# A graph layer on one core: loads of x and clearing taken off ScalarE's queue, and messages evicted ahead of the running sum

## The edit

Before, ScalarE's queue issued the three large loads of x (after steps 0, 1 and 9) and cleared ten tiles of space after each of steps 0 to 8. Now SyncE's queue, in the preparation, loads tiles 4 to 65 of x and clears 30 tiles of space, and loads tiles 66 to 97 in pieces of four in steps 1 to 9; ScalarE clears seven tiles a step. And in ScalarE's program `msg_copy` of batch t stands ahead of `sum_copy` of batch t+1.

```diff
+CLEARED = 30
@@ prepare, sync
             sp.wait_ge(consts_ready, CONSTS)
+            for i, (t0, t1) in enumerate(((2 * EARLY, 16), (16, NT - LISTS))):
+                sp.dma_start(base[:, t0:t1, :], x[t0 * P:t1 * P, :].rearrange("(t p) d -> p t d", p=P)
+                             ).then_inc(kit.x_loaded[1 + i], 16)
+            for h in range(0, CLEARED, 15):
+                clear_space(sp, kit, 0, h, 15, FLOOR, MAIN * P - FLOOR)
             clear_space(sp, kit, 0, NT - 1, 1, 0, 2 * P, kit.tail_cleared[0])
@@ spread, sync
+                    if k == 0 and j == 1 and bt == 3:
+                        sp.dma_start(base[:, NT - 4:NT - 1, :], tile_rows(kit.x, NT - 4, 3, P)).then_inc(kit.x_step, 16)
+                    if k == 0 and j == 2 and bt == 3:
+                        sp.wait_ge(kit.x_step, 16 * (q - 1))
+                        hold(kit, sp)
+                        sp.dma_start(base[:, bass.ds(4 * q + (NT - LISTS - 8), 4), :],
+                                     tile_rows(kit.x, 4 * q + (NT - LISTS - 8), 4, P)).then_inc(kit.x_step, 16)
+                    if k == 0 and j == 9 and bt == 3:
+                        sp.dma_start(base[0:kit.LAST, NT - 1, :], kit.x[N - kit.LAST:N, :]).then_inc(kit.x_rest, 16)
...
             load_run(0, 0, 1)
-            for i, (t0, t1) in enumerate(((2 * EARLY, 4 * EARLY), (4 * EARLY, 4 * EARLY + 8))):
-                sp.dma_start(base[:, t0:t1, :], kit.x[t0 * P:t1 * P, :].rearrange("(t p) d -> p t d", p=P)
-                             ).then_inc(kit.x_loaded[1 + i], 16)
@@ spread, vector
-                    if j == 9 and bt == 0:
-                        dve.wait_ge(kit.x_loaded[4], 16)
...
-                    if j == 1 and bt == 3:
-                        dve.wait_ge(kit.x_loaded[3], 16)
                     if j == 10 and bt == 3:
-                        dve.wait_ge(kit.x_loaded[5], 32)
+                        dve.wait_ge(kit.x_step, 16 * 8)
+                        dve.wait_ge(kit.x_rest, 16)
@@ spread, scalar
                 for bt in range(GROUPS_A_STEP):
+                    msg_copy(q, bt)
                     if not (k == PARTS - 1 and j == 25 and bt == 3):
                         part = k if j == 25 and bt == 2 else PARTS if k == 0 and j == 9 and bt == 2 else None
                         sum_copy(q if bt < 3 else q + 1, (bt + 1) % 4, part)
-                    msg_copy(q, bt)
...
                 if k == 0 and j < 9:
-                    clear_space(act, kit, 0, 10 * q, 10, FLOOR, MAIN * P - FLOOR)
+                    clear_space(act, kit, 0, 7 * q + CLEARED, 7, FLOOR, MAIN * P - FLOOR)
                 if k == 0 and j == 9:
-                    clear_space(act, kit, 0, 90, NT - 90, FLOOR, MAIN * P - FLOOR)
+                    clear_space(act, kit, 0, 63 + CLEARED, NT - 63 - CLEARED, FLOOR, MAIN * P - FLOOR)
                     clear_space(act, kit, 0, kit.extra0[0], EXTRA, MAIN * P, P)
...
-                if k == 0 and j in (0, 1, 9):
-                    n = {0: 0, 1: 1, 9: 2}[j]
-                    t0, t1 = ((16, 40), (40, NT - LISTS), (NT - LISTS, NT - 1))[n]
-                    act.dma_start(base[:, t0:t1, :], kit.x[t0 * P:t1 * P, :].rearrange("(t p) d -> p t d", p=P)
-                                  ).then_inc(kit.x_loaded[3 + n], 16)
-                    if n == 2:
-                        act.dma_start(base[0:kit.LAST, NT - 1, :], kit.x[N - kit.LAST:N, :]).then_inc(kit.x_loaded[5], 16)
@@ spread, gpsimd
                 if k == 0 and j == 10:
-                    pool.wait_ge(kit.space_cleared[0], 16 * 11)
+                    pool.wait_ge(kit.space_cleared[0], 16 * 13)
```

More of the change, by code:

```diff
@@ L220, in build @@
                 kit.h_stored = [sem(f"h_stored{i}") for i in range(2)]
-                kit.x_loaded = [sem(f"x_loaded{i}") for i in range(6)]
+                kit.x_loaded = [sem(f"x_loaded{i}") for i in range(3)]
+                kit.x_step = sem("x_step")
+                kit.x_rest = sem("x_rest")
                 kit.last_cleared = sem("last_tile_cleared")
@@ L991, in body @@
                 if k == 0 and j == 10:
-                    pool.wait_ge(kit.space_cleared[0], 16 * 11)
+                    pool.wait_ge(kit.space_cleared[0], 16 * 13)
                 if j == 0 and k > 0:
-                    pool.wait_ge(kit.space_cleared[k % 2], 16 * {1: 14, 2: 12, 3: 15}[k])
+                    pool.wait_ge(kit.space_cleared[k % 2], 16 * {1: 14, 2: 14, 3: 15}[k])
                 if j == 0 and k >= 2:
```

## What the kernel has to compute

```python
x = x + gnn(layernorm(x), W, bias, src, dst, edge_weight)
x = x + ffn(layernorm(x)[None], wr, br, w1, b1, w2, b2)[0]

def gnn(x, W, bias, edge_row, edge_col, edge_val):
    h = x @ W
    msgs = h[edge_col] * edge_val[:, None]
    agg = segment_sum(msgs, edge_row, num_segments=12500)
    return agg + bias
```

## The kernel as it stood

| | |
|---|---|
| median of 3 runs | 2960.9 us (2959.52 to 2969.81) |
| the profiled execution, its own time | 2965.41 us |
| its span | 2963.5 us |
| mean granted TensorE clock | 0.944 |
| TensorE busy | 2514.8 us (85%) |
| VectorE busy | 1893.3 us (64%) |
| ScalarE busy | 1054.9 us (36%) |
| GpSimd busy | 1900.0 us (64%) |
| moved by DMA | 705.15 MB, 238 GB/s |

### Profiler output for the unedited kernel

One profiled execution on the slowest core, in us unless ns is written; L12 is line 12 of the kernel. 1 busy time (PEld: TensorE's weight loads), 2 busy tenths in 40 slices (PEclk: granted clock), 3 DMA queues, 4 the chain that ended last, 5 costly groups with the idle time before them and its releaser, 6 DMA issues. The chain is left out here.

```text
span 2963.5 us, 50997 instructions
## 1 busy us (share of the span) xinstructions
PE 2514.8 (85%) x12659; PEld 2043.0 (69%) x12659; DVE 1893.3 (64%) x4128; ACT 1054.9 (36%) x3300; POOL 1900.0 (64%) x1848
## 2 busy tenths in 40 slices
PE   4677477767899999899999989999997699539997
PEld 3455355555788778688877767888776588429996
DVE  4455366555677666576766656777665599866664
ACT  3455255544333334333333333333333022122221
POOL 1566377677677767777777777777777155542443
PEclk8899799989999999999999999999999899759999
DMA  4988878799999999699999868999996799721222
GB/s 118 290 240 247 217 240 253 236 245 250 282 281 293 279 276 288 214 294 286 277 283 279 265 218 272 294 286 279 278 270 210 246 353 352 279 96 30 42 45 37
DMA packets 313254, 705.15 MB, mean 238 GB/s; under 512 B 45211, under 2 KB 158508, under 8 KB 312858
## 3 DMA queue, kind: packets, MB, share of 16 engines
q1 hardware_dynamic: 159624, 384.69, 45.5%
q0 software_dynamic: 89264, 231.89, 23.1%
q10 hardware_dynamic: 64279, 87.56, 10.3%
HBM read 378.97 MB, written 325.00 MB: 238 GB/s over the span
## 5 line engine op out<-in xcount | busy, mean ns | idle before, releaser
L1005 POOL DMA_INDIRECT space<-msg,put_row x1664 | 1615.2, 971 | 676.7 <-issue 420.4
L867 PE MATMUL msg_ps<-window,pick 128*128 128x256 f32 x3328 | 818.1, 390 | 142.1 <-ACT msg L929 128.9
L867 PEld LDWEIGHTS msg_ps<-window,pick 128*128 128x128 f32 x3328 | 638.0, 194 | 260.3 <-ACT msg L929 137.2
L877 PE MATMUL agg_ps<-held_rows,hot 128*128 128x256 f32 x2940 | 710.8, 388 | 29.1 <-DVE base L735 29.0
L929 ACT ACTIVATE msg<-msg_ps,cur 128x256 f32<-128x256 f32 x1664 | 648.9, 476 | 1.2 <-PE msg_ps L867 1.0
L877 PEld LDWEIGHTS agg_ps<-held_rows,hot 128*128 128x128 f32 x2940 | 538.5, 191 | 99.4 <-DVE base L735 24.2
L910 ACT ACTIVATE before_sum<-rank_ps 128x98 fp32r<-128x98 f32 x416 | 104.5, 251 | 1025.0 <-PE rank_ps L853 985.3
L771 DVE TENSOR_TENSOR found<-rank_ps,home 128x392 f32<-128x392 f32 x416 | 233.7, 562 | 280.8 <-ACT before_sum L910 279.9
L713 DVE TENSOR_TENSOR pick<-rel,known_ps 128x1024 f32<-128x1024 bf16 x208 | 252.7, 1215 | 145.0 <-DMA rel<-rel_rows 140.0
L779 DVE SCALAR_TENSOR_TENSOR put_row<-edges,rank 128x4 int32<-128x4 f32 x416 | 67.8, 163 | 324.0 <-DMA space<-msg,put_row 303.7
L707 DVE TENSOR_TENSOR home<-edges,known_ps 128x392 bf16<-128x392 f32 x416 | 232.0, 558 | 30.5 <-issue 14.2
(11 more groups left out here) (199 smaller groups left out, 2519.7 us busy)
## 6 DMA issues: line engine op xcount, KB each, us to landing
held_rows<-space SPq DMA_DIRECT2D x360, 642.5 KB, 6.7
rel<-rel_rows SPq DMA_DIRECT2D x208, 256.0 KB
window<-h_rows SPq DMA_DIRECT2D x208, 128.0 KB
space<-msg,put_row POOLq DMA_INDIRECT x1664
space<-zero ACTq DMA_DIRECT2D x13, 1799.0 KB, 10.9
more_rows<-space SPq DMA_DIRECT2D x32, 642.5 KB, 6.4
space<-zero ACTq DMA_DIRECT2D x9, 2248.8 KB, 13.7
space<-zero ACTq DMA_DIRECT2D x4, 3598.0 KB, 45.0
```

Source lines behind the costliest of these rows:

```text
L867: last = t_.matmul(msg_ps[half][:, i, :], lhsT=pick[:, g, e0:e0 + P], rhs=window[:, g, :], start=True, stop=True)
L877: last = t_.matmul(agg_ps[ring % 2][:, 0, :], lhsT=hot[:, ring % 2, m, :], rhs=data[:, m, 0:D], start=(m == 0), stop=(m == MAIN - 1))
L1005: pool.indirect_dma_start(out=space[k % 2], out_offset=bass.IndirectOffsetOnAxis(ap=put_row[:, bt, kk:kk + 1], axis=0), in_=msg[:, bt, kk, ...
```

## On the chip

The edit hardly moved the run time (-0.32%).

| | before | after |
|---|---|---|
| median | 2960.9 us (2958.18 to 2969.81, 7 runs) | 2952.74 us (2950.08 to 2957.4, 7 runs) |
| ratio | | 0.9968, 95% interval 0.9956 to 0.998 |
| the profiled execution's span | 2963.5 us | 2953.8 us |

The changed kernel is 0.3% faster, about 9 us.

The account below looks back on a forecast made before the run. GpSimd was taken to set the pace in parts 1 to 3, so only part 0, which also carries the node chain, could move. The terms summed to -57 + 51 = -6 us: 2955 us, range 2922 to 2990.

Parts of the forecast that it names:

- The bound: Parts 1 to 3: GpSimd sets the pace at 1.27 us a scatter, which nothing shortens, so time must move in part 0.
- The stall: Part 0, ScalarE: the 34 us spent issuing the last two loads of x behind the clearing go.
- the final clearing: Step 10: GpSimd waits for the last clearing, no longer hidden by the stall, +6 us.
- The waits for `rel`: Part 0, VectorE: 47 us of waiting for loads that compete with clearing and x, 15 us taken off.
- The wait for x: Part 0: some 8 us of waiting for x go, an estimate.
- The start: Preparation: the first window queues behind 15 MB, 53 us at 281 GB/s, +10 us.
- The order: Part 0, node chain: four message copies ahead of each sum make a pair about 11.1 us, +35 us over 48 pairs.

## Afterwards

### Why the prediction was right in its sum, and wrong in four of its terms

**Main cause.** The 34 us in which ScalarE only issued the last two loads of x are gone, and GpSimd got 8 of them back; a wait of 8 us for tiles 16 to 39 of x is gone too. With the loads of x alone moved the kernel took 0.9947 of the time before (0.9927 to 0.9968), about 16 us less. The new order in ScalarE's program takes part of that back: alone it made the kernel 1.0056 times as long (1.0039 to 1.0073), about 16 us, with x moved and the clearing as before it took the kernel from 0.9947 to 0.9993 (0.9978 to 1.0007), about 14 us, and with all transfers moved from 0.9938 (0.9918 to 0.9958) to 0.9968 and 0.9971, 9 to 10 us. What stays is 2952.7 us against 2960.9 us.

**The bound: right in the main.** The forecast said that GpSimd paces parts 1 to 3 at 1.27 us a scatter, so that only part 0 can move. 1300 to 1700 us held 315 scatters before and 314 after. The pace was read there and isn't kept everywhere: 700 to 1300 us held 457 before and 451 after, where 1.27 us a scatter would give 472. Putting the sum first in part 0 alone gave 0.9937, the same as putting it first everywhere (0.9938), although ScalarE then still waited 688 us for scatters to land.

**The stall: mechanism right, size wrong.** The forecast took off 34 us, and added 6 us for the final clearing, which the stall no longer hides. GpSimd's idle time at that place went from 34.9 us to 26.8 us, because it waits at step 10 for the clearing that goes out at the end of step 9 (1124.4 KB and 3598.0 KB). So the pair of terms is -8 us, not -28 us. It misses by 20 us; the term for the order misses by as much the other way. The clearing's issue looks harmless in the trace, 0.95 us for both; its landing is what GpSimd waits for. The Trainium skill, Perfetto Trace Analysis, in its summary of the profiler window per engine type, says that the row of a DMA issued by hardware shows the issuing and hides the movement of the data; by that rule, the trace agrees: 0.95 us against 26.8 us.

**The waits for `rel`: wrong.** 15 us were taken off because less clearing and fewer loads of x would compete with the loads of `rel`. These waits did fall, but they are not time. From 90 to 690 us VectorE waited 65.9 us before. With x alone moved it waited 70.6 us, with the early clearing too 42.1 us: 28 us less waiting, for 3 us or nothing in the time (0.9947 and 0.9938). The new order cut them more, to 30.1 us by itself, and that kernel was the slowest; with x moved it cut them from 70.6 to 28.2 us, and in the changed kernel they are 21.2 us. That a slower chain asks later, and finds the data there, would explain it; it is argued, and not shown.

**The wait for x: right.** It was put at 8 us and is gone. Together with the stall's 8 us that makes 16, which is what moving x alone measured; by scatters it is 6 more by 200 us and 7 more from 300 to 350 us, with 3 fewer in between. (That trace comes from another chip, on which the kernel before took 2962.9 us.)

**The start: right in kind, too small, and given back.** 15 MB ahead of the first window were to cost 10 us. The first scatter came at 79.1 us instead of 64.5 us, 15 us later, and the early clearing is all of that (62.6 us without it): SyncE issued the first window's load at 66.09 us, against 50.65 us before, as it was issuing the 15 MB until 64.65 us. But by 200 us both kernels had made 87 scatters. Most of the 9 that were missing at 110 us are the wait for x, as moving x alone was 6 ahead by 200 us; the rest is put down here to the 30 tiles that were no longer cleared beside the work, which is argued. In the whole time the early clearing is no loss: 0.9947 without and 0.9938 with it where the sum is first, and 0.9993 without and 0.9968 with it where the messages are, 3 and 7 us, of which neither is clear of its intervals.

**The order: mechanism right, too dear.** The forecast said that four message copies ahead of each sum lengthen the node chain to about 11.1 us a pair, above GpSimd's 10.2 us, for +35 us. Pairs of 11.0 to 11.5 us are there (515.95 to 527.30 us is 11.35 us). But the kernel before did not run its pairs at 10.2 us either: delays made most of them longer. These are ScalarE's square roots (one a pair) before, three of the five from 505.71 to 549.67 us, and the two that match their ends after:

```profile
505.71 0.29 ACT L266 ACTIVATE std<-mv,eps 128x2 f32<-128x2 f32 x1 [2.99 <-DVE mv L250]
515.37 0.30 ACT L266 ACTIVATE std<-mv,eps 128x2 f32<-128x2 f32 x1 [2.27 <-DVE mv L250]
...
549.67 0.29 ACT L266 ACTIVATE std<-mv,eps 128x2 f32<-128x2 f32 x1 [4.46 <-DVE mv L250]
```
```profile
504.46 0.30 ACT L269 ACTIVATE std<-mv,eps 128x2 f32<-128x2 f32 x1 [3.87 <-DVE mv L253]
...
550.00 0.29 ACT L269 ACTIVATE std<-mv,eps 128x2 f32<-128x2 f32 x1 [3.87 <-DVE mv L253]
```

The first pair before is a clean one of 9.66 us, but the four up to 549.67 us took 43.96 us, 10.99 us each; the four after took 45.54 us, 11.39 us each. A difference of 0.4 us over 48 pairs is 19 us, and the runs say 9 to 16 us. The error is in what the 11.1 us were compared with: a pace of GpSimd that the kernel did not have in this part.

**The sum.** A way from the kernel before to the changed one leads through kernels that were timed: moving x took it to 0.9947 (-16 us), the new order to 0.9993 (+14 us), the early clearing to 0.9968 (-7 us), -9 us in all (by ratios that come from three chips). The forecast had, for the same, -28 for stall and final clearing, -8 for the wait for x, +35 for the order, and -15 + 10 for `rel` and the start, -6 us in all. So stall and clearing were 20 us too good and the order 21 us too dear, and the two cancel. That the forecast of 2955 us came so close to 2952.7 us is luck.

**What stays open.** The lead of 6 scatters at 650 us, some 8 us, is not carried to the end of the profiled execution. It goes from 700 to 1300 us, above all in these 100 us, first before and then after:

```profile
1000.00:1100.00 100.00, 69.44 (x72) 0.95 0.96 281
```
```profile
1000.00:1100.00 100.00, 65.71 (x68) 0.91 0.95 263
```

(The columns are GpSimd's busy time with the scatters in brackets, the granted clock, the DMA share and GB/s.) A second profiled execution of the changed kernel made 74 scatters there. So the last scatter starts 2.8 us earlier than before in the first (2295.1 and 2297.9 us) and 7.7 us earlier in the second (2290.2 us). The other 6.9 us of the 9.7 us between the first pair of spans come in the last stages, which the change does not touch. Why these stretches differ between executions was not tried, nor was a kernel with the last clearing sent earlier.

### What to carry to other kernels

Before a stall is put down as a gain, look for what waits behind it: a semaphore wait that was satisfied during the stall becomes visible once it is gone, and here GpSimd still stood for 27 of 35 us. In a program with a fixed order, put first what the longest loop between engines needs, and not what an engine with slack is waiting for: with the messages copied first alone the kernel gained nothing, and the sum that came later cost 9 to 16 us. And test the halves of a change alone: here they pulled against each other, and the better half by itself is twice the gain.

### What the runs showed of the hardware

A DMA issued right behind large ones on the same queue can hold the engine that issues it, even if it is small itself. Before the change, a load of x of 3072.0 KB took 0.72 us to issue at 77.7 us, right behind 2248.8 KB of clearing. The load of 3968.0 KB at 308.2 us, right behind 1799.0 KB and 3598.0 KB of clearing on the same queue, took 15.95 us, and the 84.0 KB that came right after it, at 324.2 us, took 18.40 us; ScalarE did nothing else in that time. The two clearings ahead of them had been issued in 1.02 us together. How much must be queued before an issue is held was not tried. SyncE, with nothing to compute, spent 57.5 us from 7.06 us on issuing 15 MB in the changed kernel, and only the wait of the next block for it cost time. The Trainium skill, DMA: Bandwidth & Descriptors, under the heading that issuing engines are not separate DMA queues, says that starting DMAs from several engines at once saves the time of the sequencer alone, and calls that time usually small beside the DMA itself. By that rule, the trace agrees on the first point (238 GB/s before, 239 GB/s after, 705 MB in both), and differs on the size: here the sequencer's time was 34 us in one piece.
